# Splitting the low-rank feed-forward's ends by columns, and the first tile's projection ahead of the token product

**Profiler page.** The page is one execution under the profiler, slowest core; times in us unless marked ns, Lnnn a source line. Parts: engine busy times, 40 slices in busy tenths (PEclk is TensorE's granted clock), DMA queues, the critical chain, the costliest instruction groups (busy, mean ns, idle before and its releaser), DMA issues.

```text
span 72.0 us, 1842 instructions; the slowest of 8 cores (70.3 to 72.0 us)
## 1 busy us (share of the span) xinstructions
PE 64.9 (90%) x746; PEld 45.6 (63%) x746; DVE 38.1 (53%) x116; ACT 30.2 (42%) x57; POOL 30.3 (42%) x44
## 2 busy tenths in 40 slices
PE   4998499999999999998999999999989899799740
PEld 4992446667578887774879767774554588675410
DVE  2030654997599779872993234520178868300260
ACT  0433072204754836068317175445524506279000
POOL 7100140300820051099999999999800004940000
PEclk9999999999999999999999999999999999999999
DMA  0986998999963000000000000000000000000022
GB/s 9 302 153 69 335 256 169 369 425 407 276 182 55 0 0 0 9 0 0 0 9 0 0 0 9 0 5 0 9 0 0 0 0 0 9 0 0 0 78 72
DMA packets 2810, 5.77 MB, mean 80 GB/s; under 512 B 457, under 2 KB 1233, under 8 KB 2674
## 3 DMA queue, kind: packets, MB, share of 16 engines
q1 hardware_dynamic: 2464, 5.45, 25.3%
q0 software_dynamic: 48, 0.13, 1.3%
q10 hardware_dynamic: 290, 0.07, 0.4%
HBM read 5.38 MB, written 0.27 MB: 79 GB/s over the span
## 4 chain that ended last, share of the span: by engine, by line
PE 76%; DMA 9%; DVE 4%; ACT 3%; issue 3%; SPq 1%; DVEq 0%
PE ps L925 11%; PE ps L918 10%; DMA xT<-in_xcol 9%; PE ps L1012 7%; PE ps L878 5%; PE ps L1017 5%; PE ps L1051 5%; PE ps L1185 4%; PE ps L1231 4%; ACT kphi L503 3%; PE ps L1227 3%; PE ps L1155 2%; PE ps L968 2%; PE ps L1038 2%; DVE res L852 2%
## 5 line engine op out<-in xcount | busy, mean ns | idle before, releaser
L503 ACT ACTIVATE kphi<-ps 128x1024 f32<-128x1024 f32 x8 | 8.2, 1030 | 11.3 <-PE ps L1017 11.3
L371 POOL TENSOR_TENSOR rs<-vw,mhalf 128x2 f32<-128x2 f32 (+1 forms) x5 | 3.8, 751 | 16.4 <-DVE vw L663 16.4
L401 POOL TENSOR_TENSOR ksum<-ksum,kphi 128x1024 f32<-128x1024 f32 x4 | 9.0, 2253 | 0.6
L918 PE MATMUL ps<-wkv,xT 128*128 128x512 f32 x16 | 7.6, 598 | 0.0
L678 DVE SCALAR_TENSOR_TENSOR kvt<-ps,sc,bkv 128x512 f32<-128x512 f32 x8 | 5.8, 746 | 2.3 <-PE ps L925 2.2
L925 PE MATMUL ps<-wkv_parts,x_parts 128*128 128x512 f32 x24 | 6.7, 413 | 0.0
L1012 PE MATMUL ps<-orf,ks 32*128 32x128 f32 x128 | 5.8, 296 | 0.1
L1012 PEld LDWEIGHTS ps<-orf,ks 32*128 32x128 f32 x128 | 4.3, 185 | 2.3 <-issue 1.5
L878 PE MATMUL ps<-xT,tokw 128*128 128x256 f32 x16 | 4.3, 390 | 1.2 <-DMA xT<-in_xcol 1.2
L1017 PE MATMUL ps<-orfw,ksq 32*128 32x128 f32 x128 | 5.1, 273 | 0.0
L859 PE MATMUL ps<-ones 128*128 128x128 f32 x18 | 4.2, 430 | 1.0 <-POOL ones L356 1.0
(11 more groups left out here) (145 smaller groups left out, 123.5 us busy)
## 6 DMA issues: line engine op xcount, KB each, us to landing
restw<-in_rest_w SPq DMA_DIRECT2D x1, 1348.0 KB, 10.9
xT<-in_xcol SPq DMA_DIRECT2D x4, 256.0 KB, 7.9
xh<-in_xrow SPq DMA_DIRECT2D x4, 256.0 KB, 8.2
kvw<-in_kv_w SPq DMA_DIRECT2D x1, 512.0 KB, 3.6
qryw<-in_qry_w SPq DMA_DIRECT2D x1, 384.0 KB, 9.1
outw<-in_out_w SPq DMA_DIRECT2D x1, 384.0 KB, 7.9
out<-res SPq DMA_DIRECT2D x2, 128.0 KB
tokw<-in_tok_w SPq DMA_DIRECT2D x1, 129.5 KB, 3.5
```

Of the source, the lines that this page charges most:

```text
L371: nc.gpsimd.tensor_tensor(rs[:, cols], vw[:, 1, cols], mhalf[:, cols], ALU.pow).then_inc(rstd_ready, 1)
L401: nc.gpsimd.tensor_tensor(ksum[0:r], a, kphi[0:r, slot(g), :, :, 0:P], ALU.add).then_inc(ksum_ready, 2 if before == 1 else 1)
L503: nc.scalar.activation(by_pair, ps[0:r, S_BANK:S_BANK + PPH, 0:KD * P].rearrange("p j (k m) -> p j k m", k=KD), ACT.Exp).then_inc(phi_read ...
L918: ins = nc.tensor.matmul(ps[:, rotation_bank(e), 0:2 * D], halves(xT_chunk(c))[:, k, tile_cols(g)], wkv[:, k, :], start=k == 0, stop=k == ...
```

**Timings so far.**

- time, median of 3 runs (lowest to highest): 74.89 us (74.08 to 75.43)
- the profiled execution's own time: 74.03 us
- its span, slowest core (all cores): 72.0 us (70.3 to 72.0)
- PE busy: 64.9 us (90%)
- DVE, ACT, POOL busy: 38.1, 30.2, 30.3 us (53%, 42%, 42%)
- shares of the chain that ended last: PE 76%, DMA 9%, DVE 4%, ACT 3%, issue 3%

**Task.**

```python
def tok(x, W1, b1, W2, b2):             # T = 1: the softmax runs over one element
    energy = tanh(x @ W1 + b1) @ W2 + b2
    return (x * softmax(energy, over T)).sum(over T)
h = concat([tok(x), one_hot(x_txt) @ w])            # (2, 1056, 256)
def attn(x):                             # 16 heads of 16, 64 random features
    q, k, v = x @ Wq.T + bq, x @ Wk.T + bk, x @ Wv.T + bv
    phi(t) = (exp(t @ orf.T / 16**0.25 - sum(t*t) / (2*sqrt(16))) + 1e-6) / 8
    out = phi(q) @ (phi(k).T @ v) / (phi(q) @ phi(k).sum())
    return out @ Wo.T + bo
h = h + attn(layernorm(h))
y = layernorm(h)
h = h + gelu((y @ U1) @ V1 + b1) @ U2 @ V2 + b2     # rank 64, 1024 hidden, tanh gelu
```

**Patch.** Three things. (1) The first `up` pair (hidden blocks 0 and 1) is done in two parts by columns, 0 to 127 and 128 to 263; the first part waits only for the first part of `pr`. The GELUs of blocks 0, 1, 6 and 7 are done in two parts each, those of 2 to 5 whole. All `down` products are in two parts, which sum into two banks (5 and 7), so that the first part of the sum is complete, and copied to `uT`, before the last part. (2) The text tile's last product has V2 as the stationary side, so that its 8 rows come out transposed, 128 partitions of 2 x 8; its residual is added in that layout from `y2T` and a column of b2, and it is stored as 128 pieces of 64 bytes, turned back on the host. (3) At the start the first chunk of `xT` is issued ahead of `tokw`; `project(0)` comes ahead of `hidden(0)`, the energies of chunks 0 and 1 stand between the two halves of `project(1)` and `project(2)`, `hidden(2)` stands between `turn(0)` and `turn(1)`, VectorE does `logits(1)` before it evacuates tile 1, and the matmuls on ones ahead of all are 7 instead of 9.

```diff
...
@@ -201,14 +201,16 @@
...
         p_raw = sb("p_raw", [P, N2])
-        yb = sb("yb", [P, TILES2, D])
+        yb = sb("yb", [P, TILES2 - 1, D])
         rs2 = sb("rs2", [P, TILES2])
...
         act_ff = sb("act_ff", [P, FT, N2])
-        uT = sb("uT", [P, TILES2 * P])
-        res = sb("res", [P, TILES2, D])
+        uT = sb("uT", [P, N2])
+        res = sb("res", [P, TILES2 - 1, D])
+        yb_txt = sb("yb_txt", [P, KD, OWN_TXT])
+        res_txt = sb("res_txt", [P, KD, OWN_TXT])
...
@@ -224,10 +226,15 @@
...
         R_BANK, X2_BANK, P_BANK, ROOT_BANK = [1, 2, 0], [3, 6, 7], 4, 5
-        F_BANK, U_BANK, Y2_BANK = [1, 2, 0, 3, 6, 7, 4], 5, [2, 0, 3]
+        UPS = [(0, "first"), (1, "first"), (0, "last"), (1, "last"), (2, "all"), (3, "all"), (4, "all"), (5, "all"), (6, "all"), (7, "all")]
+        GELUS = [(0, "first"), (1, "first"), (0, "last"), (1, "last"), (2, "all"), (3, "all"), (4, "all"), (5, "all"),
+                 (6, "first"), (7, "first"), (6, "last"), (7, "last")]
+        F_BANK = {(0, "first"): 2, (1, "first"): 3, (0, "last"): 6, (1, "last"): 4, 2: 0, 3: 1, 4: 2, 5: 3, 6: 6, 7: 4}
+        U_BANK, Y2_BANK = {"first": 5, "last": 7}, [2, 0, 3]
         U1_BANK = 2
         FIRST_COLS, LAST_COLS = slice(0, P), slice(P, N2)
+        FF_COLS = {"first": FIRST_COLS, "last": LAST_COLS, "all": slice(0, N2)}
         p_first, p_last = ps[:, P_BANK, FIRST_COLS], ps[:, R_BANK[2], LAST_COLS]
...
@@ -301,6 +308,9 @@
...
+        def up_bank(i, part):
+            return F_BANK[i if part == "all" else (i, part)]
+
         def xT_chunk(c):
...
@@ -330,8 +340,8 @@
...
             sp.dma_start(kvw[:], kv_w).then_inc(kv_in, 16)
+            load_cols(0)
             sp.dma_start(tokw[:], tok_w).then_inc(tok_in, 16)
-            load_cols(0)
             load_rows(0)
...
@@ -346,9 +356,11 @@
...
-            for t in range(TILES2):
+            for t in range(TILES2 - 1):
                 sp.wait_ge(fin_ready[t], 1)
-                sp.dma_start(out[t * P:t * P + ROWS2[t], :], res[0:ROWS2[t], t, :]).then_inc(out_stored, 16)
+                sp.dma_start(out[t * P:(t + 1) * P, :], res[:, t, :]).then_inc(out_stored, 16)
+            sp.wait_ge(fin_ready[TILES2 - 1], 1)
+            sp.dma_start(out[OWN_IMG:N2, :].rearrange("t (a n) -> (t a) n", n=KD * OWN_TXT), res_txt[:].rearrange("p k t -> p (k t)")).then_inc(out_stored, 16)
             sp.wait_ge(out_stored, 16 * TILES2)
...
@@ -443,9 +454,12 @@
...
                 nc.gpsimd.tensor_tensor(rs2[:, cols], ve2[:, cols], mhalf[:, cols], ALU.pow).then_inc(rstd2_ready, 1)
-            for t in range(TILES2):
+            for t in range(TILES2 - 1):
                 pool.wait_ge(y_copied[t], 1)
                 nc.gpsimd.tensor_tensor(yb[:, t, :], y2[:, t, :], b2r, ALU.add).then_inc(yb_ready, 1)
+            pool.wait_ge(y2T_ready, TILES2)
+            by_token = b2_col.rearrange("p (k t) -> p k t", t=1).to_broadcast([P, KD, OWN_TXT])
+            nc.gpsimd.tensor_tensor(yb_txt[:], y2T[:, :, OWN_IMG:N2], by_token, ALU.add).then_inc(yb_ready, 1)
...
@@ -587,10 +601,15 @@
...
             act.wait_ge(rest_in, 16)
-            for i in range(FT):
-                act.wait_ge(ff_done, i + 1)
-                nc.scalar.activation(act_ff[:, i, :], ps[:, F_BANK[i % len(F_BANK)], 0:N2], ACT.Gelu_apprx_tanh,
+            def gelu(i, part):
+                up_of = (i, part) if (i, part) in UPS else (i, "all")
+                act.wait_ge(ff_done, UPS.index(up_of) + 1)
+                cols = FF_COLS[part]
+                nc.scalar.activation(act_ff[:, i, cols], ps[:, up_bank(*up_of), cols], ACT.Gelu_apprx_tanh,
                                      bias=b1f[:, FORDER[i]:FORDER[i] + 1]).then_inc(gelu_ready, 1)
+
+            for i, part_of in GELUS:
+                gelu(i, part_of)
...
@@ -722,8 +741,8 @@
...
             project(("kv", 0))
+            logits(1)
             project(("kv", 1))
-            logits(1)
             weights(1)
...
@@ -840,16 +859,18 @@
...
-            dve.wait_ge(u_done, 1)
-            dve.wait_ge(pool_set, 2)
-            nc.vector.tensor_copy(uT[:, 0:P], ps[:, U_BANK, 0:P]).then_inc(u_ready, 1)
-            nc.vector.tensor_copy(uT[:, P:N2], ps[:, U_BANK, P:N2]).then_inc(u_ready, 1)
-
-            for t in range(TILES2):
-                r = ROWS2[t]
+            for i, part_of in enumerate(("first", "last")):
+                cols = FF_COLS[part_of]
+                dve.wait_ge(u_done, i + 1)
+                nc.vector.tensor_copy(uT[:, cols], ps[:, U_BANK[part_of], cols]).then_inc(u_ready, 1)
+
+            for t in range(TILES2 - 1):
                 dve.wait_ge(yb_ready, t + 1)
                 dve.wait_ge(y_done, t + 1)
-                nc.vector.tensor_tensor(res[0:r, t, :], ps[0:r, Y2_BANK[t], 0:D], yb[0:r, t, :], ALU.add).then_inc(fin_ready[t], 1)
+                nc.vector.tensor_tensor(res[:, t, :], ps[:, Y2_BANK[t], 0:D], yb[:, t, :], ALU.add).then_inc(fin_ready[t], 1)
+            dve.wait_ge(yb_ready, TILES2)
+            dve.wait_ge(y_done, TILES2)
+            nc.vector.tensor_tensor(res_txt[:], halves(ps[:, Y2_BANK[TILES2 - 1], 0:KD * OWN_TXT]), yb_txt[:], ALU.add).then_inc(fin_ready[TILES2 - 1], 1)
...
@@ -905,7 +926,7 @@
...
-            def project(g):
+            def project(g, between=None):
                 e, c = ("kv", g), CHUNK_OF[g]
...
@@ -913,7 +934,10 @@
...
                     return
+                pe.wait_ge(xT_in[c], 16)
                 for k in range(KD):
+                    if k == 1 and between is not None:
+                        energies(between)
                     pe.wait_ge(centred, k + 1)
...
@@ -1072,21 +1096,19 @@
...
             pe.wait_ge(ones_set, 1)
-            keep_busy(9 * P)
+            keep_busy(7 * P)
             pe.wait_ge(warm_set, 1)
...
             mean_of(wkv_sum, wkv_added, ps[:, MEAN_BANK, 0:2 * D]).then_inc(mean_done, 1)
+            project(0)
             hidden(0)
-            project(0)
-            energies(0)
-            project(1)
+            project(1, between=0)
             hidden(1)
-            project(2)
-            energies(1)
+            project(2, between=1)
             pe.wait_ge(idn_in, 16)
             turn(0)
+            hidden(2)
             turn(1)
-            hidden(2)
             project(3)
...
@@ -1222,28 +1244,48 @@
...
-            def up(i):
-                f, rows = FORDER[i], slice(RANK * (i % 2), RANK * (i % 2 + 1))
-                nc.tensor.matmul(ps[:, F_BANK[i % len(F_BANK)], 0:N2], v1[rows, f * P:(f + 1) * P], pr[rows, :], start=True, stop=True).then_inc(ff_done, 1)
-
-            def down(i):
-                side = i % 2
-                ins = nc.tensor.matmul(ps[RANK * side:RANK * (side + 1), U_BANK, 0:N2], u2[:, FORDER[i], :], act_ff[:, i, :],
-                                       start=i < 2, stop=i >= FT - 2, tile_position=(0, RANK * side))
-                if i == FT - 1:
-                    ins.then_inc(u_done, 1)
-
+            def up(i, part):
+                f, rows, cols = FORDER[i], slice(RANK * (i % 2), RANK * (i % 2 + 1)), FF_COLS[part]
+                nc.tensor.matmul(ps[:, up_bank(i, part), cols], v1[rows, f * P:(f + 1) * P], pr[rows, cols], start=True, stop=True).then_inc(ff_done, 1)
+
+            def down(i, part):
+                side, cols = i % 2, FF_COLS[part]
+                pe.wait_ge(gelu_ready, GELUS.index((i, part) if (i, part) in GELUS else (i, "all")) + 1)
+                return nc.tensor.matmul(ps[RANK * side:RANK * (side + 1), U_BANK[part], cols], u2[:, FORDER[i], :], act_ff[:, i, cols],
+                                        start=i < 2, stop=i >= FT - 2, tile_position=(0, RANK * side))
+
+            pe.wait_ge(pr_ready, 1)
+            up(0, "first")
+            up(1, "first")
             pe.wait_ge(pr_ready, 2)
-            for i in range(FT):
-                if i >= len(F_BANK):
-                    pe.wait_ge(gelu_ready, i - len(F_BANK) + 1)
-                up(i)
-            for i in range(FT):
-                pe.wait_ge(gelu_ready, i + 1)
-                down(i)
-            for t in range(TILES2):
-                pe.wait_ge(u_ready, min(t + 1, 2))
+            up(0, "last")
+            up(1, "last")
+            up(2, "all")
+            up(3, "all")
+            pe.wait_ge(gelu_ready, 1)
+            up(4, "all")
+            pe.wait_ge(gelu_ready, 2)
+            up(5, "all")
+            pe.wait_ge(gelu_ready, 3)
+            up(6, "all")
+            pe.wait_ge(gelu_ready, 4)
+            up(7, "all")
+            for i in range(0, FT - 2, 2):
+                down(i, "first")
+                down(i + 1, "first")
+                down(i, "last")
+                down(i + 1, "last")
+            down(FT - 2, "first")
+            down(FT - 1, "first").then_inc(u_done, 1)
+            down(FT - 2, "last")
+            down(FT - 1, "last").then_inc(u_done, 1)
+            for t in range(TILES2 - 1):
+                pe.wait_ge(u_ready, t + 1)
```

(13 more changed lines are left out.)

**After the run.** The kernel now needs 5.8% more time.

The changed kernel takes 78.84 us (median; 78.5 to 79.73) where the kernel before takes 74.56 beside it: ratio 1.0579, interval 1.0495 to 1.0662, so 4.3 us slower.

A forecast was written before the change was run, and what follows sets the result against it. Both touched stages lie on the chain of waits: VectorE bounds the start's gain to 0.3 us, ScalarE paces the end, worth about 0.85. Together 1.15 us off gives 73.7 us, range 72.9 to 74.6.

The forecast's parts named there:

- With xT issued about 0.5 us sooner ... it should begin at 7.4 to 7.8.: Start: TensorE's first projection, formerly after 1.18 us idle for xT, begins at 7.4 to 7.8 us; 0.3 us gained.
- Two warm-up matmuls fewer ahead of the mean: Start, TensorE: together with xT issued sooner, lets the first product begin at 7.4 to 7.8 us; no separate size.
- The same work in another order.: Start, TensorE: the first product after the wait is the projection instead of the token product, with the work unchanged.
- strongest way to the other side: Split downs behind GELUs, late text stores, reordered start delaying chunk 0 logits and kvt; each half a microsecond, then 75.4 us.
- The end, forecast at 0.85 us: End, paced by ScalarE: gains of 0.15 + 0.2 + 0.3 + 0.2, about 0.85 us.
- the first GELU: End, ScalarE: waiting only for pr's first part and a half-width up, it starts near 62.8, 0.55 us sooner.
- The four extra GELUs: End, ScalarE: four GELUs cut in two cost an extra instruction each, estimated 0.1 us, 0.4 in all.
- the last GELU: End, ScalarE: after the cost of the cut GELUs, it ends only 0.1 to 0.2 us sooner.
- The copy and its product: End: the first columns' copy and product, formerly from 67.19 to 68.34, run under the last GELUs.
- The additions: End: three additions of 1.28 us start about 0.6 us sooner; the text's shrinks to 16 elements a partition, 0.2 us off.

**Why the prediction was wrong.**

The prediction was 73.7 us, 72.9 to 74.6, with a 3 in 100 chance of over 2% slower; the kernel took 78.84 against 74.56.

**The main cause.** With the first chunk of xT (256 KB) issued ahead of tokw (129.5 KB), the 2 KB bias row brow, on another queue and with its own issue unmoved at 1.42 us, lands later: the product that uses it started at 5.61 to 7.50 us on the eight cores (6.36 on average), 4.63 to 5.81 (5.13) before. The in-order TensorE waits for it ahead of the mean that centres the weights, although the mean does not need it. On the slowest core, which lost 6.4 us, this wait put the start of that product off by 2.2. The weights themselves did not come later: VectorE began to sum them at 4.14 to 5.49 us, 4.34 to 6.11 before. With the mean put ahead of that product, and nothing else changed back, the kernel took 75.89 us instead of 78.84, which is 3 of the 4.3 us lost; part of that may be that the moved product fills a gap in which TensorE was idle. Putting xT ahead of tokw cost time in each of four pairs of kernels that differ in nothing else: 2.1 us in the changed kernel (78.84 against 76.78), 3.8 in the changed kernel with nine matmuls on ones (78.01 against 74.21), 1.6 in the kernel before (75.95 against 74.40) and, without an interval, about 2 in the changed kernel with the old order of products (76.2 to 76.4 against 74.35).

**The other half.** With tokw ahead of xT again, 2.4 us remain: 76.78 us against 74.38 for the new end on the old start. They come from seven matmuls on ones and the new order of products together; either one alone with the new end took 74.35 and 74.21 us.

**The step that failed first: "With xT issued about 0.5 us sooner ... it should begin at 7.4 to 7.8."** The first projection began at 8.61 to 11.86 us. The forecast took one idle time, 1.18 us for xT, from the trace of one core, the slowest. Three of eight cores had that wait (0.46, 0.70 and 1.18 us); on the other five the token product followed the mean directly, filled the time of the centring, and an earlier xT had nothing to shorten. It also asked what the moved load gains, and not which transfers then stand behind it. Brow, of 2 KB, is one of the two smallest loads, and TensorE needs it first.

**"Two warm-up matmuls fewer ahead of the mean" was counted as a gain.** But the products behind them run the faster for them. Seven end at 4.34 us. On core 0 of the changed kernel each row of 512 columns behind them (one of the two entries that a matmul has in the profile) took 1027 to 1192 ns until 15.4 us, instead of 592 to 697 on that core before. Nine are no guarantee, as the first product behind them took 1.57 to 1.95 us on three of eight cores of the kernel before, against 1.10 at full rate; but with tokw first the next one, the mean, then had its normal 1.02 to 1.12 us on all eight cores of the kernel before and of its two variants that keep nine, and with seven it took 1.20 to 1.92 us on six of sixteen cores. Of the 6.4 us added on core 0, 0.91 and 0.89 come from these long rows in the two products ahead of the centring, and about 1.8 from the first projection (3.72 us instead of 1.96), 3.6 in all. With tokw first and the old order, seven instead of nine cost nothing (ratio 1.0); a token product and waits for xT lay between, which probably hid it. With the new order they cost 2.6 us (76.78 against 74.21). The two are not additive.

The Trainium skill, in "TensorE: Matmul & The Clock Gate", section "What's actually happening", says that half rate is the engine's default and that activity releases it. The trace agrees on one core of the changed kernel, core 5: after 3.16 us of idle time, 0.3 us into the next product, the granted clock fell to 0.50, which is 1.2 GHz, and rows took 1061 ns. On the other cores the length of rows alone speaks for it, and it does not follow the idle time closely: core 7 kept full rate after 1.37 us of it, and three cores of the kernel before had long rows after 0.31 us or none.

**"The same work in another order."** True of the work, not of what waits. The projection needs the centred weights, and the token product used to cover the wait for them; now TensorE idles 0.95 us there on every core, and tanh and logits of chunk 0 start behind the projection: 8.15 us from the centring to the first kvt on cores with rows of normal length, formerly 6.32 to 7.48. The forecast named this delay as part of its strongest way to the other side, at half a microsecond; it was 0.7 to 1.8 us up to kvt and 0.2 to 1.4 up to the first score. The new order alone, with the new end, did not show in the time (ratio 0.9993), so it matters by what it adds to the late brow and the long rows.

**The end, forecast at 0.85 us, was right in size inside the span.** From the first output product to the last addition it is 11.92 us instead of 12.92. The total came out nearly as forecast, in part by luck, because the terms shifted. Counted from the start of pr, the first GELU came 0.64 us sooner (forecast 0.55). The four extra GELUs took 0.61 us of it (0.15 each, where 0.1 was estimated), so that the last GELU ended only 0.03 sooner (forecast 0.15). The gain of 0.7 at the first addition came from the first half of the down products: it was done when the last GELU ended, so that the first copy began at that moment and not 0.75 us later. The copy and its product did not run under the GELUs, as the forecast had it; from the copy to the first addition it is 1.24 us, 1.15 before. The additions took 0.3 us less (forecast 0.2). Behind the last addition 0.2 us went back, with the text stored in 128 pieces: 2.3 us to the end, 1.9 to 2.3 (2.1 on average) before. But the new end on the old start took 74.38 against 74.40 us, interval 0.9931 to 1.0042, although its profiled execution was 0.9 us shorter in span. A gain in time from the end was thus not shown, and why is not settled; the slowest of eight cores is set by a start that differs from core to core by up to 1.7 us at the centring.

**The width of the range.** The start's risk was put at a few tenths on one core's trace. Time is that of the slowest of eight cores, and a start that puts each core at risk of a late row and long rows costs what the unluckiest one gets: in the profiled execution 71.8 us for the luckiest core and 76.7 for the unluckiest.

**What to carry to other kernels.**

Ask of a load that moves forward which transfers it now precedes on all queues, and which of those the engine waits for first, in its written order; look at all cores, not at the slowest alone. A product that nobody needs soon, as the spreading of a bias here, belongs behind the one on the critical path (3 us here). Issuing the 2 KB row ahead of the large loads would be the other remedy; no run tried it. Do not count matmuls on ones as removable cost: check the lengths of the first rows of real work behind them, on all cores.

**What the hardware showed.**

- Granted clock against row length. Two stretches of core 0 of the changed kernel, with the columns time, PE, PEld, DVE, ACT and POOL busy, PEclk, DMA share, GB/s:

```profile
9.00:12.00 3.00, 2.05 (x4) 0.51 (x3) 1.00 (x2) 0.60 (x1) 1.22 (x6) 1.00 0.94 202
12.00:15.50 3.50, 3.50 (x5) 1.43 (x6) 1.19 (x5) 0.00 (x0) 0.00 (x0) 1.00 0.83 262
```

  The granted clock stands at 1.00, which would be 2.4 GHz, while a row of 512 columns takes 1027 to 1192 ns instead of 592 to 697, as at 1.2 GHz. Part of the same stretch on core 5, where TensorE had stood idle for 3.16 us, shows the clock at 0.50 with rows of 1061 ns:

```profile
9.00:10.00 1.00, 1.00 (x3) 0.34 (x1) 0.00 (x0) 0.60 (x1) 0.55 (x3) 0.50 1.17 315
```

  So the two lengths are the two levels of the clock, and at the start of a kernel the row lengths tell which it is; the clock column told it on one core of seven. The Trainium skill, in "TensorE: Matmul & The Clock Gate", section "Seeing it yourself", warns that clock events in traces of this chip can be unreliable.

- Whether the rows are long differs from core to core with the same program: after 1.37 us idle core 7 ran brow's product in 1.10 us, after 1.27 us core 2 took 2.04.

- A 2 KB load issued at the same 1.42 us landed at about 7.0 us on core 0, and before by 4.97 at the latest, with 256 KB instead of 129.5 KB issued on another queue just ahead of it. By the DMA records of the traces it went as one packet, which took 0.08 us on most cores and started at 3.74 to 5.09 us before and at 4.97 to 6.21 after; so most of the time up to its landing went by before it started. When it started, the other queue's packets begun by then held 642 KB on average over the cores before and 763 KB after, where 641.5 KB and 768 KB had been issued ahead of it. The Trainium skill, in "DMA: Bandwidth & Descriptors", section "Queues, rings and completion order", says that each DMA engine takes turns between queues by whole packets. By such turns alone the row should get in well before both large loads are out; here it started about when both had gone out, so on this point the measurement decides, and why it waits so long is not settled.
